# Border columns on ScalarE, column products earlier on TensorE, and outputs placed between evictions on VectorE

**Trace summary.** How to read it: one execution, slowest core, us unless ns; L and a number is a source line. 1 busy time by engine, 2 the same in 40 slices (tenths; PEclk the granted TensorE clock), 3 DMA queues, 4 the chain that set the end, 5 groups by cost and what they waited for, 6 DMA issues and landing times. The chain is left out here.

```text
span 107.5 us, 1661 instructions
## 1 busy us (share of the span) xinstructions
PE 98.7 (92%) x416; PEld 58.5 (54%) x416; DVE 87.2 (81%) x124; ACT 78.6 (73%) x180; POOL 68.3 (64%) x81
## 2 busy tenths in 40 slices
PE   6999899999987999799989999999899999999930
PEld 3424385984763467246744765467347844764510
DVE  4659999989499998999999999999999751236860
ACT  0648795899949399939993999399939983779600
POOL 5749999799997998299939798969840100010000
PEclk9999999999999999999999999999999999999999
DMA  0999999999994999999999999973233254105774
GB/s 18 301 335 364 393 413 423 418 414 425 402 417 155 315 392 307 376 299 338 343 397 383 424 369 431 364 273 130 80 118 110 82 190 148 56 0 192 235 246 147
DMA packets 10199, 30.16 MB, mean 281 GB/s; under 512 B 740, under 2 KB 1286, under 8 KB 10188
## 3 DMA queue, kind: packets, MB, share of 16 engines
q1 hardware_dynamic: 10060, 29.96, 75.6%
q10 hardware_dynamic: 128, 0.09, 0.3%
HBM read 21.66 MB, written 8.39 MB: 279 GB/s over the span
## 5 line engine op out<-in xcount | busy, mean ns | idle before, releaser
L1154 PE MATMUL U<-X,M 128*128 128x512 f32 x60 | 29.5, 611 | 2.7 <-DVE outs L881 2.7
L685 POOL TENSOR_TENSOR sq<-xin 128x1024 f32<-128x1024 f32 (+1 forms) x13 | 29.6, 2280 | 0.3 <-DMA xin<-in_x 0.3
L676 POOL TENSOR_TENSOR lr<-xin 128x1020 f32<-128x1020 f32 (+1 forms) x16 | 29.3, 1834 | 0.0
L1090 PE MATMUL hps<-x1T,W1s 128*128 128x512 f32 (+1 forms) x72 | 29.2, 549 | 0.0
L881 DVE SCALAR_TENSOR_TENSOR outs<-U,fac,X 128x512 f32<-128x512 f32 x30 | 21.5, 747 | 5.7 <-ACT X L493 4.9
L1090 PEld LDWEIGHTS hps<-x1T,W1s 128*128 128x128 f32 x72 | 13.3, 190 | 13.5 <-issue 10.5
L422 ACT ACTIVATE xps<-xin,cdia,nzR 128x1024 f32<-128x1024 f32 (+1 forms) x11 | 12.8, 1167 | 10.3 <-DVE X L828 8.4
L431 ACT ACTIVATE x1T<-tps 128x512 f32<-128x512 f32 x33 | 17.8, 588 | 1.7 <-PE tps L1077 1.5
L1077 PEld LDWEIGHTS tps<-ident,X 128*128 128x128 f32 x132 | 15.4, 144 | 6.5 <-issue 4.5
L1077 PE MATMUL tps<-ident,X 128*128 128x128 f32 x132 | 17.7, 275 | 0.6 <-DVE X L803 0.5
L493 ACT ACTIVATE X<-U 1x512 f32<-1x512 f32 x29 | 16.2, 577 | 2.2 <-PE U L1154 2.1
(11 more groups left out here) (122 smaller groups left out, 91.3 us busy)
## 6 DMA issues: line engine op xcount, KB each, us to landing
xin<-in_x SPq DMA_DIRECT2D x11, 1536.0 KB, 9.8
out<-outs SPq DMA_DIRECT2D x14, 504.0 KB
xin<-in_x SPq DMA_DIRECT2D x5, 512.0 KB, 7.4
out<-outs SPq DMA_DIRECT2D x4, 252.0 KB
xin<-in_x SPq DMA_DIRECT2D x2, 256.0 KB, 3.1
xin<-in_x SPq DMA_DIRECT2D x2, 252.0 KB
xin<-in_x SPq DMA_DIRECT2D x4, 66.0 KB
W1s<-in_L_cond_W SPq DMA_DIRECT2D x1, 256.0 KB, 7.1
```

What stands on the lines that cost most here:

```text
L676: pool.tensor_tensor(to[:, :, 1:D - 1], src[:, :, 0:D - 2], src[:, :, 2:D], ALU.add).then_inc(s_lr, 1)
L685: pool.tensor_tensor(sq[:, p % 3, 0:w, :], x3[:, p % XS, 0:w, 0, :], x3[:, p % XS, 0:w, 2, :], ALU.add).then_inc(s_ud, 1)
L1090: last = mm(hps[:, part], W1s[:, c, :], x1T[:, k % 2, c, part], start=(c == 0), stop=(c == DC - 1))
L1154: mm(bank(j), M4[:, k % 2, i - GB * k, :], X1[:, i, :], start=True, stop=True).then_inc(s_U, 1)
```

**Old kernel.**

| | us |
|---|---|
| median of 3 runs | 109.39 (109.16 to 109.64) |
| the profiled execution's own time | 109.27 |
| its span in the trace | 107.5 |
| TensorE busy | 98.7 (92%) |
| VectorE busy | 87.2 (81%) |
| ScalarE busy | 78.6 (73%) |
| GpSimd busy | 68.3 (64%) |

**Reference program.**

```python
lap_x = y[:, :, l-1] - 2 * y + y[:, :, l+1]   # reflected at the first and last column
lap_y = y[:, j-1, :] - 2 * y + y[:, j+1, :]   # reflected at the first and last row
x = x + zX * lap_x + zY * lap_y + zR * x * (1 - x)
```

```python
scores = tanh(x @ W1 + b1) @ v
p = softmax(where(mask, scores, -1e30))       # mask: l <= j for prompt type 0
x = x + (p @ x) / count(mask)
```

**Change tried.** Six edits. The two border columns of `lr` are made by ScalarE (twice the neighbour inside) instead of GpSimd; VectorE's last step of an eviction and SyncE's load into the slot wait for that too. TensorE makes the columns of v and b1 between the turns of tiles 1 and 0 instead of behind the first W1 product. ScalarE's factor of pair 2k+4 comes ahead of exp in stage k (k from 2 on), and that of pair 2k+5 behind the weights; before, pairs 2k+5 and 2k+6 stood there, both ahead of the weights. The four small activations for the half pair (`halves_taken`) go from stage 1, behind the weights, to stage 4, ahead of them. GpSimd does the running sums of stage 0 between the two additions of pair 6. VectorE does only the first step of pair 6 ahead of the first outputs, and in stage k evicts pairs 2k+4 and 2k+5 behind two outputs each instead of 2k+5 and 2k+6.

```diff
--- before.py
+++ after.py
@@ -167,6 +167,7 @@
         s_fast = sem("s_fast")
         s_sq = sem("s_sq")
         s_lr = sem("s_lr")
+        s_side = sem("s_side")
         s_A = sem("s_A")
         s_near = sem("s_near")
         s_u = sem("s_u")
@@ -291,6 +292,7 @@
                 if p >= XS:
                     q = p - XS
                     sp.wait_ge(s_lr, q + 1)
+                    sp.wait_ge(s_side, q + 2)
                     if q in ASIDE:
                         sp.wait_ge(s_ux, aside(q))
                         sp.wait_ge(s_ud, aside(q))
@@ -393,6 +395,11 @@
             nc.scalar.activation(spare[:, :], one[:, :], ACT.Exp)
 
 
+            def sides(p, hs):
+                act_to, act_from = lr[:, p % 3, hs, 0:D:D - 1], xin[:, p % XS, hs, 1:D - 1:D - 3]
+                nc.scalar.activation(act_to, act_from, ACT.Copy, scale=2.0).then_inc(s_side, 1)
+
+
             def squared_first():
                 for h, s_done in ((FIRST, s_sq0), (1 - FIRST, s_sq)):
                     x_there(act, 0, h)
@@ -400,6 +407,7 @@
                         act.wait_ge(s_off, 1)
                         nc.scalar.activation(cdia[:, 0:2], off[:, :], ACT.Identity, bias=one[:, 0:1]).then_inc(s_dia, 1)
                     nc.scalar.activation(sq[:, 0, h, :], xin[:, 0, h, :], ACT.Square).then_inc(s_done, 1)
+                    sides(0, slice(h, h + 1))
 
             def squared(p):
                 w = len(tiles_of(p))
@@ -408,6 +416,7 @@
                 if p >= 3:
                     act.wait_ge(s_ev, p - 2)
                 nc.scalar.activation(sq[:, p % 3, 0:w, :], xin[:, p % XS, 0:w, :], ACT.Square).then_inc(s_sq, 1)
+                sides(p, slice(0, w))
 
 
             def factor_of_x(p):
@@ -597,8 +607,8 @@
                 if k == KG - 1:
                     tanh_last()
                 carry(j + 1)
-                if 2 * k + 5 < PAIRS:
-                    factor_of_x(2 * k + 5)
+                if 2 <= k < KG - 1:
+                    factor_of_x(2 * k + 4)
                 exp(k)
                 if k + 1 < KG:
                     keep_scores(k)
@@ -606,11 +616,11 @@
                         keep_x1T(i)
                     carry(j + 2)
                     carry(j + 3)
-                    if 2 * k + 6 < PAIRS:
-                        factor_of_x(2 * k + 6)
+                    if k == 4:
+                        halves_taken()
                     weights(k)
-                    if k == 1:
-                        halves_taken()
+                    if 2 * k + 5 < PAIRS:
+                        factor_of_x(2 * k + 5)
                 else:
                     exp_last()
                     weights(k, (0, 1))
@@ -662,7 +672,6 @@
                 src, to = xin[:, 0, :, :], lr[:, 0, :, :]
                 for h, s_done in ((FIRST, s_lr0), (1 - FIRST, s_lr)):
                     x_there(pool, 0, h)
-                    pool.tensor_tensor(to[:, h, 0:D:D - 1], src[:, h, 1:D - 1:D - 3], src[:, h, 1:D - 1:D - 3], ALU.add)
                     pool.tensor_tensor(to[:, h, 1:D - 1], src[:, h, 0:D - 2], src[:, h, 2:D], ALU.add).then_inc(s_done, 1)
 
             def left_right(p):
@@ -672,7 +681,6 @@
                     x_there(pool, p, h)
                 if p >= 3:
                     pool.wait_ge(s_ev, p - 2)
-                pool.tensor_tensor(to[:, :, 0:D:D - 1], src[:, :, 1:D - 1:D - 3], src[:, :, 1:D - 1:D - 3], ALU.add)
                 pool.tensor_tensor(to[:, :, 1:D - 1], src[:, :, 0:D - 2], src[:, :, 2:D], ALU.add).then_inc(s_lr, 1)
 
             def above_below(p):
@@ -724,7 +732,11 @@
             left_right_first()
             for p in range(1, 5):
                 local(p)
-            for k in range(KG):
+            local(5)
+            left_right(6)
+            sums(0)
+            above_below(6)
+            for k in range(1, KG):
                 if 2 * k + 5 < PAIRS:
                     local(2 * k + 5)
                 sums(k)
@@ -800,18 +812,24 @@
                                              op0=ALU.mult, op1=ALU.add).then_inc(s_part, 1)
                     dve.wait_ge(s_part, 1)
                     dve.wait_ge(s_sum, 1)
+                    dve.wait_ge(s_side, turned_as(h) + 1)
                     vec.scalar_tensor_tensor(out=X1[:, h, :], in0=lr[:, 0, h, :], scalar=z[:, 0, 0:1], in1=xps[:, h, :],
                                              op0=ALU.mult, op1=ALU.add).then_inc(s_done, 1)
 
 
-            def evict(p):
+            def evict_begin(p):
+                w, n, to = len(tiles_of(p)), kind(p), home(p)[:, 0:len(tiles_of(p)), :]
+                dve.wait_ge(s_u, aside(p))
+                if n == 2:
+                    dve.wait_ge(s_cz2, 4)
+                vec.tensor_tensor(to, to, xin[:, p % XS, 0:w, :], ALU.mult).then_inc(s_ux, 1)
+
+            def evict(p, begun=False):
                 w, n, to = len(tiles_of(p)), kind(p), home(p)[:, 0:len(tiles_of(p)), :]
                 if p in ASIDE:
                     m = aside(p)
-                    dve.wait_ge(s_u, m)
-                    if n == 2:
-                        dve.wait_ge(s_cz2, 4)
-                    vec.tensor_tensor(to, to, xin[:, p % XS, 0:w, :], ALU.mult).then_inc(s_ux, 1)
+                    if not begun:
+                        evict_begin(p)
                     dve.wait_ge(s_ux, m)
                     dve.wait_ge(s_ud, m)
                     vec.scalar_tensor_tensor(out=to, in0=sq[:, p % 3, 0:w, :], scalar=z[:, 1, n:n + 1], in1=to,
@@ -825,6 +843,7 @@
                                              op0=ALU.mult, op1=ALU.add).then_inc(s_sqd, 1)
                     dve.wait_ge(s_sqd, m)
                 dve.wait_ge(s_lr, p + 1)
+                dve.wait_ge(s_side, p + 2)
                 vec.scalar_tensor_tensor(out=X1[:, 2 * p:2 * p + w, :], in0=lr[:, p % 3, 0:w, :], scalar=z[:, 0, n:n + 1], in1=to,
                                          op0=ALU.mult, op1=ALU.add).then_inc(s_ev, 1)
 
@@ -914,18 +933,17 @@
                 evict(p)
             evict(4)
             evict(5)
-            evict(6)
+            evict_begin(6)
             for k in range(1, KG - 1):
                 j = GB * (k - 1)
                 factors(k - 1)
                 middle(j)
-                if 2 * k + 5 < PAIRS:
-                    evict(2 * k + 5)
+                evict(2 * k + 4, k == 1)
                 if k == KG - 2:
                     decision()
                 middle(j + 2)
-                if 2 * k + 6 < PAIRS:
-                    evict(2 * k + 6)
+                if 2 * k + 5 < PAIRS:
+                    evict(2 * k + 5)
 
             def general(n):
                 lk = glink[n]
@@ -1173,16 +1191,16 @@
             warm(512)
             stencil_first()
             stencil(1)
-            for i in (FIRST, 1 - FIRST):
-                turn(i)
+            turn(FIRST)
+            pe.wait_ge(s_rows, 32)
+            pe.wait_ge(s_zlast, 2)
+            mm(col[:, 0:1], rows[:, 0, :], one[0:1, 0:1], start=True, stop=True)
+            mm(col[:, 1:2], rows[:, 1, :], one[0:1, 0:1], start=True, stop=True).then_inc(s_col, 1)
+            turn(1 - FIRST)
             stencil(2)
             for i in (2, 3):
                 turn(i)
             w1_product(0, slice(0, 2 * P))
-            pe.wait_ge(s_rows, 32)
-            pe.wait_ge(s_zlast, 2)
-            mm(col[:, 0:1], rows[:, 0, :], one[0:1, 0:1], start=True, stop=True)
-            mm(col[:, 1:2], rows[:, 1, :], one[0:1, 0:1], start=True, stop=True).then_inc(s_col, 1)
             stencil(4)
             for i in (4, 5):
                 turn(i)
```

**Effect.** Faster: a run takes 1.2% less time than it did.

The changed kernel takes 108.34 us (median of 20 runs) against 109.52 us for the kernel before in the same comparison: ratio 0.988, 95% interval 0.986 to 0.991. That is 1.2% faster; the forecast of 107.1 us is 2.0% less than the execution profiled before. The profiled execution took 108.81 us, span 107.0, and lies in the upper part of its runs (107.5 to 109.2 for all but one, which took 111.22).

A forecast was written before the change was run, and what follows sets the result against it. VectorE was taken to set the pace from 32 to 84 us, TensorE close behind. Pair 15 done earlier gives -2.3 us, the landing 0.1: 109.27 - 2.2 = 107.1 us, range 106.1 to 108.5.

The forecast's parts named there:

- The sum: Whole kernel: -2.3 us from pair 15 done at 82.6 instead of 84.92, and 0.1 for the landing: -2.2 us.
- the nine handovers: Between ScalarE and VectorE: each factor ready 0.1 to 0.2 us before VectorE needs it, so no wait.
- the landing of the two rows: Rows of v and b1, near 10.5 us: landing at 10.6, TensorE's wait priced at 0.1 us.
- My upper bound: Rows of v and b1: at most 3.3 us after issue, as the edge rows, so 10.8 and a 0.3 us wait.
- rival 3: Column products near 10.5 us: rows land L late, gain 2.3 - L, at 13.9 us 110.4 us; chance 0.06.
- signs of being wrong: VectorE waiting for factors every stage, chain through outputs behind 76 us, or TensorE's wait near 11 us over 1 us.
- a landing at 9.5 us: Rows of v and b1: estimate from the Trainium skill's 2.0 us per transfer, making the sum 0.1 us better.
- the gain of the move: Start of TensorE's path: column products leave it, 0.53 us less 0.10 for borders, first tanh 0.43 us earlier.
- rival 2: Handovers: ScalarE paces VectorE, nine late factors cost 0.15 us each, 108.4 us, or 109.3 at 0.25 each; chance 0.19.
- the hole at pair 7: VectorE idles from 34.9 to 36.3 us for ScalarE's factor of pair 7: 1.4 us, bounds 0.2 and 1.6.
- rival 1: TensorE becomes the bound if pair 7's factor holds VectorE 0.8 us less: 106.2 us; chance 0.20.
- 0.2 us for the half-pair steps: Stage 4: four small steps ahead of the weights delay the factor of pair 13 by 0 to 0.93 us, counted 0.2.

The follow-up runs named there:

- orders alone: Kernel before with only the new orders of ScalarE, VectorE and GpSimd, border columns and column products as before; 107.16 us, ratio 0.981.
- columns moved alone: Kernel before with only the column products moved ahead of the turn of tile 0; 110.05 us, ratio 1.007.
- factor of pair 7 first: Changed kernel with the rows of v and b1 issued early and, in stage 1, the factor of pair 7 ahead of the weights; 106.99 us, ratio 0.978.
- borders alone: Kernel before with only the border columns moved from GpSimd to ScalarE; 109.51 us, ratio 0.999.
- rows later: Changed kernel, v and b1 issued only after waiting for ScalarE's square of pair 1; one run, 110.11 us beside 110.23 for the kernel before.
- changed, again: The changed kernel measured a second time, unaltered, against the kernel before; 108.54 us against 109.29, ratio 0.991.

**Why the prediction was right, and where it was short.**

**Right: what bounds the kernel and what the orders do.** The outputs put ahead take all 2.7 us out of TensorE's waits. The sum, taken from the second W1 product on, was -2.3 + 0.43 = -1.87 us; measured 79.98 - 78.08 = 1.90. VectorE's 10.57 us a stage held, the nine handovers held (it waited for two factors only, pair 7 and pair 13, the latter 0.19 us against 0.2), and pair 15 bounds the end as forecast, 84.09 for the turn. That the sum agrees to 0.03 us is chance: counted from the second W1 product, pair 15 was done 0.3 us earlier than forecast (83.95 - 24.59 = 59.36 us against 82.6 - 22.91 = 59.69, where 22.91 is 23.34 - 0.43), and the last W1 product followed 2.95 us behind that instead of 2.63.

**Failed: the landing of the two rows.** The step "I take 10.6, in between, and price the wait at 0.1 us" was the wrong term. The products started at 12.23: 1.6 us later. 0.4 us of that is the later issue, since the issue follows the diagonal activation, which was 0.36 us later in this execution; 1.2 us is the landing, 4.4 us instead of the 3.1 that I took. My upper bound, the edge rows' 3.3 us, was too low: it was one execution's figure for transfers issued 4 us earlier, and from the end of their issues to the diagonal activation the profiles of the unchanged issue order show 2.6 us (orders alone) to 3.8 us (columns moved alone). This is rival 3 in a mild form, to which I gave a chance of 0.06, and one of my signs of being wrong came true: TensorE's wait near 11 us exceeds 1 us (1.39). The rival's formula, 2.3 - L with L = 12.23 - 10.5, gives a gain of 0.6 us, 108.7 us; the profiled execution took 108.81. The page of the Trainium skill that I weighed (DMA: Bandwidth & Descriptors, Anatomy of one DMA) gives its 2.0 us beside the bytes for transfers issued by GpSimd; these are ScalarE's, and an estimate by that figure, a landing at 9.5 us, was further off. That the edge rows bore out a short transfer passing the loads was too quick a reading.

**Half right: the gain of the move.** The forecast counts 0.43 us from the column products leaving TensorE's path. With the rows there in time and the activation where the profile before has it, the second W1 product came 0.57 us earlier (22.77 with the factor of pair 7 first, activation at 6.85; 23.34 before, 6.87). With the activation at 6.30 it came no earlier, and the medians show no gain. The prediction took TensorE's 0.5 us hole ahead of the turn of tile 0 as fixed; it was 0.23 us in the profile with the activation at 6.31.

**Right by luck: the range.** Its upper end of 108.5 us was there for rival 2, factors late at each handover. That did not come; 108.34 us lies in the range through another loss of about that size, the landing.

**Right by luck: the hole at pair 7.** I put 1.4 us of it on the path. It was 1.02 us in the trace, and the run without it moved the end by 0.07 us. Through TensorE's products, the carries and the factor of pair 8 a second path of the same length ended at the same place; "each factor is 0.1 to 0.2 us in time" was the hint. The number held since both paths gave the same. For the same reason rival 1, with its 106.2 us if that hole were smaller, could not have come true by that.

**Right: the small terms.** Border columns 0.10 us each, felt ahead of the first tanh only (16.56 us with the borders alone against 16.47 before, from the diagonal activation to the second W1 product), nothing on GpSimd; loads not felt; 0.2 us for the half-pair steps.

**What to carry to other kernels.**

A queue entry that is moved earlier takes its wait along, and all that is queued behind it: price the data's arrival, not the hole it is put into, and ask whether the hole is there in every execution. Where the trace doesn't show when a transfer landed, the time of a similar one, in one execution and some us earlier, is no upper bound; issue it earlier with the move, for which no cost showed here. And before a hole is put on the path, look for a second path that ends at the same instruction; removing the hole gains only their difference.

**What the runs showed of the hardware.**

Two transfers of 512 bytes were issued by ScalarE at 7 to 9 us, while the loads of x kept the DMA engines busy (370 GB/s between issue and products in the changed kernel, 372 with the rows later). TensorE's wait for them ended 4.2 to 4.5 us after their issue, in all five executions with a wait. Issued 3.5 us earlier they were there by 10.39 us at the latest, which bounds their time only at some 6 us. Whether the loads make the 4.2 to 4.5 us isn't shown: no run issued the two without them.

In one profile of the changed kernel (changed, again), the wait of 1.53 us was followed by a lower granted clock. The stretch from 14.0 to 16.7 us (its length, busy us and instructions of PE, PEld, DVE, ACT and POOL, granted clock, DMA share, GB/s):

```profile
14.00:16.70 2.70, 2.70 (x6) 1.09 (x5) 0.01 (x1) 2.56 (x7) 2.40 (x2) 0.55 1.04 421
```

The stencil of pair 2 in TensorE's timeline of that profile:

```profile
13.13 3.52 PE L1084 MATMUL xps<-xin,tri 128*128 128x512 f32 x4
```

A granted clock of 0.55 is near the lower of the two levels (1.2 of 2.4 GHz), and the stencil took 3.52 us instead of 1.88. TensorE had been idle for 1.53 us ahead of the column products. With waits of 1.17, 1.39, 1.70 and 3.15 us in the other profiles the clock stayed at 1.00 there. So the length of the wait alone doesn't decide it, and that the wait brought the fall about isn't shown by this one case.
